# Finer waits of TensorE in a two-layer graph kernel: projections block by block, high parts first, one bank moved to the end

## The edit

Four things are moved in the TensorE program; no matmul is added or dropped. `project` gets a form that finishes output block 0 before it begins block 1; it then needs both high blocks at its start and both low blocks after four matmuls. It is used for the layer 0 projection of the second graph and both layer 1 projections. Score tile 0 takes its four products with `sTh` first and waits for the second block of `sTl` only before the two with `sTl`. The weighted values go high(0), high(1), low(0), low(1), then tiles 2 and 3; tile 3 uses bank 1, and the wait for M1 stands before it. Two tiles of the second graph's values come ahead of a wait.

```diff
@@ -62,7 +62,7 @@
         BANK_S2PROJ = (6, 2)
         BANK_V = (4, 5, 6, 7)
         BANK_S = (2, 3, 4, 5)
-        BANK_PV = (0, 1, 2, 3)
+        BANK_PV = (0, 2, 3, 1)
         BANK_S2 = ((4, 5, 6, 7), (5, 6, 0, 2))
         BANK_V2 = ((4, 1, 3, 2), (5, 6, 4, 0))
         BANK_SMALL = 7
@@ -667,7 +667,7 @@
                 pe.wait_ge(xn2_by_dve, n.count(T - ACT_XN2, T - ACT_XN2))
                 transposed(xn2, h2T_psum)
 
-            def project(n, weight, h, bank, high_sem, low_sem, done):
+            def project(n, weight, h, bank, high_sem, low_sem, done, by_block):
 
                 (wh, wl), (hh, hl) = weight, h
 
@@ -681,6 +681,15 @@
                     accumulate(ps[:, bank + k], [(wh[:, q, cols], hl[:, q]) for q in range(KD)], begins=False
                                ).then_inc(done, 1)
 
+                if by_block:
+                    pe.wait_ge(high_sem, n.count(KD, 2))
+                    for k in range(KD):
+                        high(k, 0)
+                        high(k, 1)
+                        if k == 0:
+                            pe.wait_ge(low_sem, n.count(KD, 2))
+                        low(k)
+                    return
                 pe.wait_ge(high_sem, n.count(KD, 1))
                 for k in range(KD):
                     high(k, 0)
@@ -700,32 +709,55 @@
                                                                  (hl[:, q, rows_t], Wvh[:, q]))]).then_inc(v_psum, 1)
 
             def scores(n, t):
+                rows_t = slice(t * P, (t + 1) * P)
+                hh, hl = hT[n.number]
                 if t == 0:
+                    pe.wait_ge(sTh_ready, n.count(KD, KD))
+                    pe.wait_ge(sTl_ready, n.count(KD, 1))
+                    accumulate(ps[:, BANK_S[t]], [(sTh[:, q, rows_t], h[:, q]) for q in range(KD) for h in (hh, hl)],
+                               ends=False)
                     pe.wait_ge(sTl_ready, n.count(KD, KD))
+                    accumulate(ps[:, BANK_S[t]], [(sTl[:, q, rows_t], hh[:, q]) for q in range(KD)], begins=False
+                               ).then_inc(s_psum, 1)
+                    return
                 if t == 2:
                     pe.wait_ge(e_ready, n.count(2, 1))
-                rows_t = slice(t * P, (t + 1) * P)
-                hh, hl = hT[n.number]
                 accumulate(ps[:, BANK_S[t]],
                            [pair for q in range(KD) for pair in ((sTh[:, q, rows_t], hh[:, q]),
                                                                  (sTh[:, q, rows_t], hl[:, q]),
                                                                  (sTl[:, q, rows_t], hh[:, q]))]).then_inc(s_psum, 1)
 
-            def weighted_values(n, t):
+            def high_rows(n, t):
                 rows_t = slice(t * P, (t + 1) * P)
                 bank = ps[:, BANK_PV[t], 0:VC]
-                if t == 0:
-                    pe.wait_ge(vl_ready, n.count(2, 2))
                 for j in range(T):
                     if t == 0:
                         pe.wait_ge(ph_ready, n.count(T, j + 1))
                     accumulate(bank, [(Ph[:, j, rows_t], vh[:, j])], begins=j == 0, ends=False)
                     accumulate(bank[:, 0:D], [(Ph[:, j, rows_t], vl[:, j])], begins=False, ends=False)
+
+            def low_rows(n, t):
+                rows_t = slice(t * P, (t + 1) * P)
+                bank = ps[:, BANK_PV[t], 0:VC]
                 for j in range(T):
                     if t == 0:
                         pe.wait_ge(pl_ready, n.count(T, j + 1))
                     mm = accumulate(bank, [(Pl[:, j, rows_t], vh[:, j])], begins=False, ends=j == T - 1)
                 mm.then_inc(pv_psum, 1)
+
+            def weighted_values(n, last_bank_sem):
+
+                pe.wait_ge(vl_ready, n.count(2, 2))
+                high_rows(n, 0)
+                pe.wait_ge(pl_ready, n.count(T, 1))
+                high_rows(n, 1)
+                low_rows(n, 0)
+                low_rows(n, 1)
+                high_rows(n, 2)
+                low_rows(n, 2)
+                pe.wait_ge(last_bank_sem, 1)
+                high_rows(n, 3)
+                low_rows(n, 3)
 
             def scores2(n, tiles):
 
@@ -800,10 +832,12 @@
                 mm.then_inc(bias_psum, 1)
 
             def project_s(n):
-                project(n, (M0h, M0l), hT[n.number], BANK_SPROJ[n.number], hTh_ready, hTl_ready, sT_psum)
+                project(n, (M0h, M0l), hT[n.number], BANK_SPROJ[n.number], hTh_ready, hTl_ready, sT_psum,
+                        n is second)
 
             def project_s2(n):
-                project(n, (M1h, M1l), h2T[n.number], BANK_S2PROJ[n.number], h2Th_ready, h2Tl_ready, s2T_psum)
+                project(n, (M1h, M1l), h2T[n.number], BANK_S2PROJ[n.number], h2Th_ready, h2Tl_ready, s2T_psum,
+                        True)
 
 
             score_bias()
@@ -835,14 +869,13 @@
                                                                       (wqkl[:, KD + q, cols], wqkh[:, q]))])
             mm.then_inc(m1_psum, 1)
             pe.wait_ge(v_ones, 1)
-            weighted_values(first, 0)
-            pe.wait_ge(m1_ready, 1)
-            for t in range(1, T):
-                weighted_values(first, t)
-
+            weighted_values(first, m1_ready)
+
+            values(second, 0)
+            values(second, 1)
             pe.wait_ge(sTl_ready, second.count(KD, KD))
-            for t in range(T):
-                values(second, t)
+            values(second, 2)
+            values(second, 3)
             pe.wait_ge(x1_ready, first.count(T, T))
             scores(second, 0)
             scores(second, 1)
@@ -851,8 +884,7 @@
             scores(second, 3)
             pe.wait_ge(e_ready, second.count(2, 2))
             project_s2(first)
-            for t in range(T):
-                weighted_values(second, t)
+            weighted_values(second, m1_ready)
             for t in range(T):
                 scores2(first, (t,))
 
```

## What the kernel has to compute

```python
h = relu(layernorm(x))
weight = adj * exp((h @ Wq.T + bq) @ (h @ Wk.T + bk).T)
x = x + (weight / sum(weight, axis=2)) @ (h @ Wv.T + bv)      # layer 0
h = relu(layernorm(x))
q, k = split(h @ Wqk)
w = einsum('bid,bid->bi', q, adj @ k) / 16
x = x + softmax(w, axis=1)[:, :, None] * (h @ Wv1)            # layer 1
```

## The kernel as it stood

| what | value |
|---|---|
| time, median of 3 | 80.85 us (80.8 to 81.36) |
| the profiled execution: its own time / its slowest core's span | 80.6 us / 78.6 us |
| TensorE busy | 72.5 us, 92% of the span |
| VectorE / ScalarE / GpSimd busy | 54.6 / 32.2 / 23.7 us |
| TensorE busy, 20 to 40 us and 40 to 60 us | 20.00 and 20.00 us |
| chain that ended last | TensorE 84%, DMA 9% (the weights awaited until 8.7 us) |
| granted TensorE clock, cores 0 to 7 | 0.991 to 1.000 |

### One profiled run, no edit

The page is one execution under the profiler, slowest core; times in us unless marked ns, Lnnn a source line. Parts: engine busy times, 40 slices in busy tenths (PEclk is TensorE's granted clock), DMA queues, the critical chain, the costliest instruction groups (busy, mean ns, idle before and its releaser), DMA issues.

```text
span 78.6 us, 1227 instructions; the slowest of 8 cores (77.8 to 78.6 us)
## 1 busy us (share of the span) xinstructions
PE 72.5 (92%) x444; PEld 64.5 (82%) x444; DVE 54.6 (70%) x154; ACT 32.2 (41%) x61; POOL 23.7 (30%) x27
## 2 busy tenths in 40 slices
PE   4995599999999999999999999999999999999920
PEld 4994498897787899999978789998889868899910
DVE  0098119979799926998886998788898460953540
ACT  0600346379997809001569875000055070315200
POOL 4025000050994000000589999200700000307300
PEclk9999999999999999999999999999999999999999
DMA  0989997898899999720000000000000000000573
GB/s 7 271 143 198 257 264 132 131 343 225 224 265 302 308 196 204 263 96 0 0 0 0 4 0 0 0 0 0 0 0 8 0 0 0 0 0 14 193 256 71
DMA packets 6101, 8.59 MB, mean 109 GB/s; under 512 B 336, under 2 KB 3536, under 8 KB 6096
## 3 DMA queue, kind: packets, MB, share of 16 engines
q1 hardware_dynamic: 5680, 8.00, 39.0%
q10 hardware_dynamic: 416, 0.52, 2.3%
HBM read 7.48 MB, written 1.05 MB: 109 GB/s over the span
## 4 chain that ended last, share of the span: by engine, by line
PE 84%; DMA 9%; POOL 1%; ACT 1%; issue 1%; DVE 1%; POOLq 0%
PE ps L638 78%; DMA wk_sb<-wk 9%; PE ps L645 3%; PE ps L656 1%; ACT s2Th L303 1%; DVE x L628 1%; POOL ident L240 0%; PE ps L778 0%; PE ps L770 0%; POOL ones L236 0%; PE ps L774 0%; POOL ident L237 0%; PE ps L813 0%; POOLq L240 0%; POOL neg_half L238 0%
## 5 line engine op out<-in xcount | busy, mean ns | idle before, releaser
L213 POOL TENSOR_TENSOR rstd<-ve,neg_half 128x4 f32<-128x4 f32 x3 | 3.5, 1175 | 27.5 <-DVE ve L404 27.5
L229 POOL TENSOR_TENSOR adj_in<-adj_in,mask_all 128x512 f32<-128x512 f32 x8 | 10.0, 1287 | 1.1 <-DVE xn L424 1.1
L638 PE MATMUL ps<-vh,Ph 128*128 128x258 f32 x32 | 8.1, 285 | 0.0
L638 PE MATMUL ps<-vl,Ph 128*128 128x256 f32 x32 | 8.0, 282 | 0.0
L234 POOL TENSOR_TENSOR x<-sv,x 128x256 f32<-128x256 f32 x4 | 2.9, 733 | 14.1 <-ACT sv L317 14.0
L783 PE MATMUL ps<-ones 128*128 128x128 f32 x38 | 6.1, 335 | 1.0 <-POOL ones L236 1.0
L783 PEld LDWEIGHTS ps<-ones 128*128 128x128 f32 x38 | 5.9, 248 | 1.0 <-POOL ones L236 1.0
L460 DVE TENSOR_TENSOR ps<-ps,adjT_in 128x512 f32<-128x512 f32 x8 | 5.6, 696 | 1.6 <-ACT ps L291 1.6
L638 PE MATMUL ps<-hTh,sTh 128*128 128x512 f32 x16 | 6.6, 412 | 0.0
L638 PE MATMUL ps<-hTl,sTh 128*128 128x512 f32 x16 | 6.3, 395 | 0.0
L638 PE MATMUL ps<-hTh,sTl 128*128 128x512 f32 x16 | 6.3, 395 | 0.0
(11 more groups left out here) (140 smaller groups left out, 200.2 us busy)
## 6 DMA issues: line engine op xcount, KB each, us to landing
adjT_in<-adjT SPq DMA_DIRECT2D x2, 1024.0 KB, 15.7
adj_in<-adj SPq DMA_DIRECT2D x2, 1024.0 KB, 17.6
x_in<-x SPq DMA_DIRECT2D x1, 512.0 KB, 7.6
wqkT_sb<-wqkT SPq DMA_DIRECT2D x1, 512.0 KB, 8.8
mask_all<-nodemask SPq DMA_DIRECT2D x2, 256.0 KB, 17.2
out<-x SPq DMA_DIRECT2D x2, 256.0 KB, 2.9
out<-x SPq DMA_DIRECT2D x4, 128.0 KB, 2.3
wq_sb<-wq_cols SPq DMA_DIRECT2D x1, 262.0 KB, 5.1
```

The source lines that it names most:

```text
L213: nc.gpsimd.tensor_tensor(rstd[:], ve[:], neg_half[:], ALU.pow).then_inc(rstd_sem, 1)
L229: nc.gpsimd.tensor_tensor(adj_t, adj_t, mask_all[n.number][:], ALU.mult).then_inc(adjm_ready, 1)
L638: mm = nc.tensor.matmul(out_ap, stationary, moving, start=begins and i == 0, stop=ends and i == len(pairs) - 1)
```

## Forecast, written ahead of the run

The prediction took TensorE as the limit where the change acts. Its terms, 0.28 + 0.23 = 0.5 us off 80.85, gave 80.35 us, range 79.9 to 80.95.

## Timing with the edit

New time over old: 0.9935, so faster.

The changed kernel takes 80.65 us (median of 20 executions) and the kernel before, measured beside it, 81.17 us (median of 20). The ratio is 0.9935 with a 95% interval of 0.9916 to 0.9955. On 81.17 us that is 0.53 us less, between 0.37 and 0.68.

A forecast was written before the change was run, and what follows sets the result against it.

The forecast's parts named there:

- Limit: Where the change acts, TensorE is busy 20.00 of 20 us, so a wait costs only if matmul starts drift apart.
- Score tile 0: Gap before score tile 0: 0.18 us wait for the second sTl block plus up to 0.10; high parts first saves 0.28 us.
- M1's bank: Wait for M1 in the weighted values: 0.13 us plus 0.10 of restart; with the bank last, 0.23 us goes.
- The last projection: Second graph's layer 1 projection: 0.17 us wait for s2Th saved, about 0.15 us paid at its start; counted as nothing.
- The other projections and the wait moved among the values: Other two projections by block and the moved wait before the values: in dense stretches, so nothing.
- VectorE's slack: Second graph's weighted tile 0 reaches VectorE about 1 us later; slack of 0.2 us keeps layer 1 from slipping, otherwise 81.2 us.

## Review

### Why the prediction was right, and where it was not

The forecast was 80.35 us from 80.85, a gain of 0.5 us or 0.6%. Measured was a gain of 0.53 us (0.37 to 0.68) or 0.65%, from 81.17 to 80.65 us. The distances between fixed points of TensorE's program show 0.45 to 0.46 us of it: 0.29 and 0.24 us gained, 0.07 us lost. That the forecast came within 0.03 us of the timed gain is in part luck, as it left out that loss. **The main cause of the gain is two waits of TensorE that no longer hold up its stream: the one ahead of score tile 0 and the one for M1.** The first is worth 0.29 us and the second 0.24 us. With only these two parts changed the kernel ran at 0.9938 of the time before (0.9905 to 0.997), the whole change at 0.9935 (0.9916 to 0.9955).

- **Limit.** The prediction took TensorE as the limit throughout the stretch, so that a wait costs just what it drives two starts apart. That held. From the first matmul of the first projection to the transposes of the second graph's h the eight cores took 9.12 to 9.13 us before and 8.79 to 8.86 after; from there to the transposes of the first graph's layer 1 h, 19.58 to 19.60 and then 19.34 or 19.35. The next stretch stayed at 17.69 to 17.71 us, so none of the gain came back there.
- **Score tile 0, forecast 0.28 us (0.18 us of waiting and 0.10 us for the restart of the stream).** Measured 0.29 us, and the same with this part alone (the first of these stretches went from 9.12 to 8.83 us; 0.9963 of the time, 0.9945 to 0.998). So the restart was right to count.
- **M1's bank, forecast 0.23 us.** Measured 0.24 us, and the same with the bank and its wait moved alone (the second stretch went from 19.59 to 19.35 us; 0.9982 of the time, 0.9963 to 1.0001). Taking the high parts of two tiles first is not needed: the low parts of the weights had been written by 28.0 us, over 2 us before they were used.
- **The last projection, forecast zero. This is the step that missed.** The prediction set a late start of about 0.15 us against 0.17 us of wait saved and counted nothing. The late start is 0.18 us (1.59 to 1.77 us after the transposes of the second graph's layer 1 h), and from the projection's first matmul to the first score matmul only 0.11 us is saved (3.25 to 3.14), so 0.07 us is lost. With only the projections changed the kernel ran at 1.0015 of the time before (0.9998 to 1.0032). In the profiled cores both sides of that term were off by a little. ScalarE ends its second high block 1.73 us after the transposes, 0.14 us later than the old start, and the projection starts 0.04 us after that end (60.20 and 60.24 us). From the projection's first matmul to its last low one 2.67 us pass, and 2.63 before; 0.03 us of that is the restart (0.35 us between the first two starts, 0.32 before). At the other end the score matmul follows the small transpose of the first graph's maxima by 0.15 us instead of 0.30, so 0.15 of the 0.17 us of waiting is saved. 0.18 and 0.04 lost, 0.15 saved: 0.07 us.
- **The other projections and the wait moved among the values, forecast nothing.** The two stretches behind the first are 19.59 and 17.70 us with the projections changed alone, as before. The wait among the values lies in the first of the two, and there the whole change and the bank alone both take 19.35 us.
- **VectorE's slack, forecast 0.2 us.** A residual here is VectorE's work on one tile of weighted values of the second graph. The prediction put the first at 50.1 us instead of 49.1, and the fourth in time for tile 3 at 53.4 (by its own numbers 50.1 + 3 x 1.05 = 53.25, a slack of 0.15 us). In the changed kernel the first starts at 49.82 us. TensorE's weighted values start 0.25 us earlier there (47.22 against 47.47 us), so this is a delay of 0.97 us, as forecast. VectorE's timeline of the kernel before, first and last residual, and of the changed kernel, first and last two:

```profile
49.10 0.17 DVE L469 RECIPROCAL row_inv<-ps 128x1 f32<-128x1 f32 x1
...
53.40 0.17 DVE L469 RECIPROCAL row_inv<-ps 128x1 f32<-128x1 f32 x1 [0.29 <-PE ps L638]
```

```profile
49.82 0.17 DVE L469 RECIPROCAL row_inv<-ps 128x1 f32<-128x1 f32 x1 [1.08 <-PE ps L638]
...
51.94 0.15 DVE L469 RECIPROCAL row_inv<-ps 128x1 f32<-128x1 f32 x1
52.12 0.48 DVE L472 SCALAR_TENSOR_TENSOR x<-ps,row_inv,x_in 128x256 f32<-128x256 f32 x1
52.64 0.43 DVE L476 BATCH_NORM_STATS2 st<-x 128x6 f32<-128x256 f32 x1
53.17 0.17 DVE L469 RECIPROCAL row_inv<-ps 128x1 f32<-128x1 f32 x1
```

The residuals follow each other every 1.05 to 1.07 us, so the fourth could have started at 52.99 and starts at 53.17 us, 0.20 us after TensorE's last weighted value has given way at 52.97, as before (53.20 and 53.40). 0.18 us of slack are left, where the kernel before had 0.27 to 0.29 us of idle time ahead of each of the last three. This part of the change uses up slack and brings nothing.

The absolute time was off by more than the gain: the kernel before measured 80.85 us in 3 executions and 81.17 us in 20, so the forecast 80.35 lies 0.30 us under the measured 80.65, and the gain is off by 0.03 us.

### What to carry to other kernels

On an engine whose busy share is near 100%, list the places where two starts are farther apart than their neighbours: here the two that were freed gave back their excess plus the restart of the matmul after it (0.18 + 0.10 us forecast ahead of score tile 0 and 0.29 measured, 0.13 + 0.10 at the wait for M1 and 0.24 measured), and places without such excess gave nothing, however coarse their wait looked. Before making a consumer finish in smaller pieces, look at what the new order needs earlier: here it moved one wait of 0.17 us from the end of a projection to a wait of 0.21 us at its start, and moving that too brought up the next one. When a change has several parts and is worth 0.6%, cut the trace at fixed points of the program; here the stretches separated parts of 0.1 us that the timed runs could not.

### What the runs showed of the hardware that had not been expected

**How steady the stretches are.** In each of seven kernels (before, after and five variants), the stretch from the transposes of the second graph's h to those of the first graph's layer 1 h is the same within 0.02 us on all eight cores, and the next one, to the transposes of the second graph's layer 1 h, is 17.69 to 17.71 us everywhere. The first matmul of the first projection, with which the dense part begins, starts between 11.33 and 12.92 us, depending on core and execution. It hangs on the landing of the weights: of the chain that ended last, the wait for them is 7.02 us before and 7.30 us after, and in the same two cores that matmul starts at 12.29 and 12.58 us. That scatter of 1.6 us is far above that of the stretches behind it, so it is the likeliest reason why a part worth 0.1 us is lost in the timed runs; no run here held it fixed.

**The restart of a stopped stream.** In a running stream the load of the next stationary operand starts one matmul ahead of its use: in the changed kernel's last projection the load at 60.35 us belongs to the matmul at 60.59. After a wait both start together, at 60.24 us, and the next matmul follows after 0.35 us, not 0.23. At a wait, about 0.1 us is thus paid beyond the waiting. The same distance appears without any wait where the load is late: in the kernel before, this projection's first load starts at 60.28 and its matmul at 60.30 us, behind a small transpose, and the next matmul follows after 0.32 us. So most of the restart was paid at that place before the change too. The Trainium skill, "TensorE: Matmul & The Clock Gate", section "Architectural detail: the array is 16× 32×32, not 1× 128×128", says that TensorE can pull weight loads ahead of matmuls in flight; the loads of the running stream agree with it. The program puts each wait ahead of load and matmul both, so the load cannot run ahead there. With the changed kernel's projections started on the first high block alone the same was seen again: a load held until 61.34 us let its matmul start on time, and what followed that pair of matmuls came 0.11 us late.

**The distance between matmuls.** At a granted clock of 1.0 (the level of 2.4 GHz) in the profiled core's rows, matmuls of 512 columns start 0.23 us apart and of 256 columns 0.12 us. The Trainium skill, "TensorE: Matmul & The Clock Gate", section "Back-to-back issue gap", has 131 ns for 512 columns in a sustained stream, and 518 cycles (about 216 ns) for the gap of an isolated matmul. The stream here does not reach the first figure and lies near the second; the measurement decides.
